# Layer 3 up to its first quarter: one product for both logits, grams and the first inversion placed among the values

**Profiler page.** One profiled execution on the slowest core, in us unless ns is written; L12 is line 12 of the kernel. 1 busy time (PEld: TensorE's weight loads), 2 busy tenths in 40 slices (PEclk: granted clock), 3 DMA queues, 4 the chain that ended last, 5 costly groups with the idle time before them and its releaser, 6 DMA issues.

```text
span 2826.6 us, 39680 instructions
## 1 busy us (share of the span) xinstructions
PE 2538.6 (90%) x14024; PEld 1618.7 (57%) x14024; DVE 1832.2 (65%) x3690; ACT 1325.4 (47%) x3394; POOL 1238.9 (44%) x1120
## 2 busy tenths in 40 slices
PE   6787799999999999988999999999998787888888
PEld 3475355555555555554456666666555556676766
DVE  5777466776777767655787777776664463656633
ACT  4575524334344343334456666664453323455442
POOL 2553267777677776762572333331000451233331
PEclk8899899999999999988999999999998886899998
DMA  4463300000000000007512222221101342212113
GB/s 168 145 205 113 100 1 1 1 1 1 1 1 1 1 1 1 1 1 218 117 53 67 68 68 67 61 65 44 31 1 39 109 136 64 58 42 55 40 43 97
DMA packets 187476, 161.37 MB, mean 57 GB/s; under 512 B 98784, under 2 KB 165792, under 8 KB 186464
## 3 DMA queue, kind: packets, MB, share of 16 engines
q1 hardware_dynamic: 164496, 92.80, 12.1%
q0 software_dynamic: 22784, 66.05, 7.5%
HBM read 129.03 MB, written 59.51 MB: 67 GB/s over the span
## 4 chain that ended last, share of the span: by engine, by line
PE 43%; DVE 6%; ACT 3%; issue 1%; DMA 1%; POOL 1%; SPq 0%; POOLq 0%; DVEq 0%; ACTq 0%
PE bank L65 37%; PE bank L2095 4%; ACT L3306 1%; DVE work L3367 0%; ACT weights_odd L3034 0%; DVE weights_odd L3415 0%; DVE weights_odd L3417 0%; DVE work L3415 0%; DVE work L3199 0%; DVE weights_even L3367 0%; DVE work L3566 0%; DVE work L2051 0%; PE bank L2981 0%; PE bank L668 0%; DMA chunk_grams<-work 0%
## 5 line engine op out<-in xcount | busy, mean ns | idle before, releaser
L1531 POOL TENSOR_TENSOR work<-work 128x512 f32<-128x512 f32 x384 | 488.9, 1273 | 299.9 <-DVE work L1523 280.2
L65 PE MATMUL bank<-work 64*128 64x256 f32 (+5 forms) x4384 | 585.7, 350 | 26.6 <-ACT work L3345 7.6
L65 PE MATMUL bank<-weights_odd,normed_channels 128*128 128x512 f32 (+3 forms) x1152 | 518.7, 559 | 53.2 <-DVE work L1523 52.7
L65 PEld LDWEIGHTS bank<-work 64*128 64x128 f32 (+4 forms) x4384 | 410.5, 170 | 226.7 <-issue 144.8
L1523 DVE TENSOR_TENSOR work<-bank,work 128x512 f32<-128x512 f32 x360 | 244.4, 686 | 112.8 <-PE bank L65 101.5
L2065 ACT ACTIVATE work<-bank,work 128x256 f32<-128x256 f32 x512 | 235.5, 472 | 141.8 <-DVE work L2051 141.7
L65 PEld LDWEIGHTS bank<-weights_odd,normed_channels 128*128 128x128 f32 x1152 | 185.6, 196 | 180.1 <-DVE work L1523 99.4
L1598 ACT ACTIVATE work<-bank,work 128x256 f32<-128x256 f32 x256 | 118.8, 469 | 295.3 <-DVE work L1585 295.1
L2051 DVE TENSOR_REDUCE work<-bank 128x2 f32<-128x512 f32 x256 | 164.6, 684 | 141.5 <-PE bank L65 141.3
L595 POOL DMA_INDIRECT weights_even<-in_L_Wx,expert_slots x112 | 111.7, 997 | 324.8 <-PE bank L668 259.3
L65 PE MATMUL bank<-work,weights_odd 128*128 128x512 f32 (+2 forms) x520 | 198.9, 504 | 24.6 <-ACT work L3331 10.3
(11 more groups left out here) (343 smaller groups left out, 4423.6 us busy)
## 6 DMA issues: line engine op xcount, KB each, us to landing
filter_matrices<-in_L_filters SPq DMA_DIRECT2D x24, 512.0 KB, 8.4
work<-filter_matrices SPq DMA_DIRECT2D x16, 768.0 KB, 5.8
weights_even<-noted_rows SPq DMA_DIRECT2D x56, 132.0 KB, 2.8
noted_rows<-in_empty SPq DMA_DIRECT2D x11, 660.0 KB, 9.7
noted_rows_in<-in_empty SPq DMA_DIRECT2D x8, 660.0 KB, 10.2
weights_odd<-noted_rows_in SPq DMA_DIRECT2D x40, 132.0 KB, 2.2
work<-token_rows SPq DMA_DIRECT2D x16, 256.0 KB, 3.3
token_rows_out<-in_zeros SPq DMA_DIRECT2D x6, 640.0 KB, 20.9
```

What stands on the lines that cost most here:

```text
L65: return pe.matmul(out, lhsT, rhs, start=first, stop=last, skip_group_check=True)
L1531: gp.tensor_tensor(self.sum_of(p), self.sum_of(p), self.product_of(p), ALU.add).then_inc(s["l1_add"], 1)
```

**Old kernel.**

- median of 3 runs: 2835.57 us (2833.21 to 2839.99)
- the profiled execution: 2828.4 us, span 2826.6 us, mean granted clock 0.937
- PE busy: 2538.6 us (90%), 14024 instructions
- DVE busy: 1832.2 us (65%), 3690 instructions
- ACT busy: 1325.4 us (47%)
- POOL busy: 1238.9 us (44%)
- PE's granted clock by 40ths of the span, the last ten: 8 8 8 6 8 9 9 9 9 8 (tenths)

**Computes.**

```python
q = _short_conv(x @ Wq.T, conv_q); k = _short_conv(x @ Wk.T, conv_k); v_direct = _short_conv(x @ Wv.T, conv_v)
beta = sigmoid(x @ Wb.T)
A = where(tri_strict, -(kb @ k^T), 0)                   # a chunk's gram, 32 x 32
T = solve_triangular(eye - A, eye, lower=True)          # the inversion
u = T @ (v * beta); w = T @ kb
...                                                     # recurrence over the chunks
local_s, local_m, local_l = _fir(v_direct, fir_s), _fir(v_direct, fir_m), _fir(v_direct, fir_l)
probs = softmax((einsum('bld,hpd->blhp', x, gate_w) + gate_b) / temp)    # path logits: 4 heads x 5 paths
o = probs[0] * local_s + probs[1] * local_m + probs[2] * local_l + probs[3] * delta_out + probs[4] * v_direct
# experts
logits = x @ Wg                                         # router logits: 8 experts
top_vals, top_idx = top_k(softmax(logits), 2)
loc = cumsum(onehot(flat_idx)) - 1; keep = loc < C      # counts give each token its slot
```

**Patch.**

- Router logits and path logits come from one product of 28 columns a tile, in two banks of 16 tiles; the 32 + 32 products of 20 columns are gone.
- Counts are made in slots 0 and 1 (before 1 and 3), the betas in slots 0 and 1 (before 5 and 8).
- The first quarter's grams stand together in slots 4 and 5 (before 2 and 3 for one group, 6 and 7 for the other), with two banks in turn and eight SBUF places; a group goes out in four transfers over all heads instead of sixteen.
- The first inversion runs on VectorE in slots 6 to 9, ten steps a slot, ahead of the filters.
- The zeros of the diagonal tiles come from a memset on VectorE after the filters, instead of four transfers after the sums. The SyncE queue issues diagonals and the next triangles before the expert weights.
- Four of the eight token transposes for the experts move into slots 5 to 8.
- Memory is laid out anew for this.

```diff
@@ vector_softmax
+        if sources is not None:
+            width = self.width // len(sources)
+            for i, source in enumerate(sources):
+                last = v.tensor_copy(by_expert(self.logit[:, i * width:(i + 1) * width]), source)
+            last.then_inc(s["route"], 1)
...
-V_BETAS = {5: range(0, GROUPS // 2), 8: range(GROUPS // 2, GROUPS)}
+V_BETAS = {0: range(0, GROUPS // 2), 1: range(GROUPS // 2, GROUPS)}
...
@@ tensor_logits
-        self.router.tensor_logits(pe, on, g)
+        s = self.k.sem
+        on.wait_ge(s["l3_small"], self.SMALL)
+        on.wait_ge(s["ln_done"], GROUPS * self.n + g + 1)
+        if g == GROUPS // 2:
+            on.wait_ge(s["l3_taps"], 6)
+        for t in range(TPG * g, TPG * (g + 1)):
+            last = mm(pe, self.routed(t // L3_HALF)[:, t % L3_HALF, :], self.k.xn[:, t * P:(t + 1) * P], self.Wgp)
+        if g == GROUPS - 1:
+            last.then_inc(s["logits"], 1)
...
-    def tensor_paths(self, pe, on, half):
...
@@ banks
-        self.b_front, self.b_gram, ... = b[0], b[1], ...
+        self.b_front, self.b_gram, ... = b[0], (b[1], b[4]), ...
-        self.b_path, self.b_count, self.b_gates = b[4], b[7], b[4]
+        self.b_route, self.b_count, self.b_gates = (b[4], b[7]), (b[1], b[4]), b[4]
...
-    def sync_zeros(self, sp, on):
...
+    def vector_zeros(self, v, on):
+
+        self.done(on, "l3_fir_mm", FIR_MM, L3_STRIPS - 1, "odd")
+        v.memset(self.diag, 0.0).then_inc(self.k.sem["l3_setup"], 1)
...
@@ tensor_block_gates
         on.wait_ge(s["l3_probs"], 36)
+        on.wait_ge(s["route"], self.router.at + self.COUNTED)
+        self.front_done(on, "l3_front_act", FRONT_ACT, GPQ - 1, ("gram", L3_H - 1))
...
@@ scalar_front, the copy of a gram
-            m = L3_H * g + h
+            uses = L3_H * (g - GPQ) + h
             self.front_done(on, "l3_front_mm", FRONT_MM, g, ("gram", h))
-            if m >= 2:
-                on.wait_ge(s[f"landed{3 + h % 2}"], self.LANDED + 16 * L3_CPT * (m // 2))
-            a.activation(self.gram[h % 2], self.b_gram[:, :], ACT.Copy).then_inc(done, 1)
+            if uses >= 2:
+                on.wait_ge(s[f"landed{3 + h % 2}"], self.LANDED + self.GRAMS * (uses // 2 + 1))
+            dst = self.gram[h % 2] if n >= 0 else cols(self.gated, L3_H * g + h)
+            a.activation(dst, self.b_gram[h % 2 if n < 0 else 0][:, :], ACT.Copy).then_inc(done, 1)
...
@@ sync_diagonals
-        on.wait_ge(s["landed7"], self.LANDED + self.ZEROS)
+        on.wait_ge(s["l3_setup"], self.SETUP + 3)
...
@@ the slots
-    EARLY = ((1,), (4, 5), (6, 7), (8, 9)), ((0,), (1,), (3,), (4,), (5,), (6, 7), (8, 9), ())
+    EARLY = (0,), (1,), (3,), (4,), (5,), (6, 7), (8, 9), ()
+    EARLIER = {0: ((0, (1,)),), 1: ((0, (4, 5)),), 2: ((1, (1,)),), 3: ((1, (4, 5)),), 4: ((0, (6, 7, 8, 9)),), 5: ((1, (6, 7, 8, 9)),)}
...
-    COUNTS = (1, 3)
+    COUNTS = (0, 1)
-    STAGES = (10, 11, 12, 13, 15, 17, 19, 21)
+    STAGES = (5, 6, 7, 8, 10, 11, 13, 15)
...
@@ vector
         for slot in range(self.FIRST):
-            if slot in (0, 3):
-                for _ in paths:
+            if slot in (0, 5):
+                for _ in self.vector_paths(v, on, slot // 5):
                     pass
-                paths = self.vector_paths(v, on, slot // 3)
             for f in self.front_steps(-1, slot):
                 self.vector_front(v, on, *f)
-            next(paths, None)
-            next(paths, None)
-            for _ in range(3):
+            for _ in range((0, 5, 6, 6, 12)[min(slot, 4)]):
                 next(route, None)
             if slot == V_SLOTS - 1:
                 self.vector_block_gates(v, on)
             if 0 <= slot - V_SLOTS < L3_STRIPS:
                 self.vector_filter(v, on, slot - V_SLOTS)
-            for _ in range(4 * (slot >= self.INVERT_FIRST)):
+            for _ in range(10 * (slot >= 6) - 6 * (slot >= V_SLOTS)):
                 next(first, None)
         for _ in chain(first, route):
             pass
+        self.vector_zeros(v, on)
         self.vector_unit(v, on, False)
...
@@ sync
+        self.sync_betas(sp, on)
         for j in range(GPQ):
             self.sync_grams(sp, on, 0, j)
-        self.sync_betas(sp, on)
         self.sync_triangles(sp, on, 0)
...
         self.sync_inverses(sp, on, 0)
-        on.wait_ge(s["landed6"], self.LANDED + self.BETAS + 16)
+        self.sync_diagonals(sp, on, 0)
+        self.sync_triangles(sp, on, 1)
         for e in range(2):
             self.sync_weights(sp, on, e)
-        self.sync_zeros(sp, on)
-        self.sync_diagonals(sp, on, 0)
         for n in range(3):
             self.sync_place(sp, on, n)
-        self.sync_triangles(sp, on, 1)
```

More of the change, by code:

```diff
@@ L2396 @@
 V_ACT = tuple(x for s in range(V_SLOTS) for x in [("silu", s)] * (s < GROUPS) +
-              [("tokens", s - 2, 0), ("tokens", s - 2, 1)] * (s >= 2) +
-              [("beta", g) for g in V_BETAS.get(s - 1, ())])
+              [("beta", g) for g in V_BETAS.get(s, ())] +
+              [("tokens", s - 2, 0), ("tokens", s - 2, 1)] * (s >= 2))
 FIR_MM = ("even", "odd")
@@ L2401, with by_front @@
 L3_SUMS = L3_BLOCK * L3_BLOCKS // GW
[L2402 to L2408, removed]
+def by_front(early, late, last=()):
+    of = lambda fronts, parts: tuple((what, g) for n in fronts for what, kind in parts for g in [n + GPQ * (kind == "k")] if 0 <= g < GROUPS)
+    return of(range(-GPQ, 0), early) + of(range(-GPQ, 0), last) + of(range(GPQ), early + last) + of(range(GPQ, GROUPS), late + last)
 GRAMS = tuple((("gram", h), "k") for h in range(L3_H))
 EARLY_ACT = tuple((what + " " + n, n) for what, n in (("silu", "q"), ("square", "q"), ("silu", "k"), ("square", "k"), ("ln", "q"), ("root", "q"),
-                                                      ("ln", "k"), ("root", "k"))) + GRAMS
+                                                      ("ln", "k"), ("root", "k")))
 LATE_ACT = (("copy q", "q"), ("copy k", "k")) + EARLY_ACT
@@ L2416 @@
 LATE_DVE = tuple(((n, j), n) for n in "qk" for j in range(L3_CONV)) + EARLY_DVE
-FRONT_MM = by_front((("q", "q"), ("k", "k"), ("norm q", "q"), ("norm k", "k"), ("gate q", "q"), *GRAMS))
-FRONT_ACT = by_front(EARLY_ACT, LATE_ACT)
+MM_PARTS = (("q", "q"), ("k", "k"), ("norm q", "q"), ("norm k", "k"), ("gate q", "q"))
+FRONT_MM = by_front(MM_PARTS, MM_PARTS, GRAMS)
+FRONT_ACT = by_front(EARLY_ACT, LATE_ACT, GRAMS)
 FRONT_DVE = by_front(EARLY_DVE, LATE_DVE)
@@ L2498, in __init__ @@
         self.conv_w = [c[:, i * L3_CONV:(i + 1) * L3_CONV] for i in range(3)]
-        self.Wp, self.row = take(L3_NP), take(L3_H * (L3_PATHS + 2))
+        self.Wgp, self.row = take(EXPERTS + L3_NP), take(L3_H * (L3_PATHS + 2))
         self.consts = take(3 * P + 2 * L3_BLOCK + 3 * TILES)
@@ L2519, in __init__ @@
         self.is_first, self.row_gate = [[a[:, 2 * i:2 * i + 2] for i in range(4)] for a in self.kept]
-        self.Wg, self.probs, self.block_gates = take(EXPERTS), take(TILES * L3_NP), take(GW)
+        self.probs, self.block_gates = take(TILES * L3_NP), take(GW)
         self.gate_b, self.log_t = self.row[:, 0:L3_NP], self.row[:, L3_NP:L3_NP + L3_H]
@@ L2541, in __init__ @@
         self.strip = [a.rearrange("p (c w) -> p c w", c=L3_WIDE) for a in work.ring(L3_RING, L3_WIDE * L3_FIRS_OUT * L3_BLOCK)]
-        work.take(2 * GW)
+        self.tri = work.take(L3_CHUNK ** 2)
         kk1 = work.take(TPQ * P)
[L2544 to L2550, removed]
+        squares, self.scaled = [[self.gated[:, (3 * i + j) * GW:(3 * i + j + 1) * GW] for j in range(3)] for i in range(2)]
+        self.taps = [*taps_qk, self.product[:, 0:GW]]
+        behind = Arena(k.work, work.at, at + P // 2 * L3_BLOCKS)
+        self.u, self.w = behind.take(TPQ * P), behind.take(TPQ * P)
+        self.diag, self.S, self.s = behind.take(TPQ * L3_H * P), behind.ring(2), behind.ring(2)
+        behind = Arena(k.work, at + P // 2 * L3_BLOCKS, at)
+        self.inv, self.products = behind.take(L3_CHUNK ** 2), behind.take((L3_CHUNK - 1) ** 2)
         self.q, self.kk = [q0, behind.take(TPQ * P)], [kk0, kk1, behind.take(TPQ * P)]
@@ L2653, in vector_unit @@
     def vector_unit(self, v, on, first):
-        s, at = self.k.sem, self.SETUP + 2 * (not first)
+        s, at = self.k.sem, self.SETUP + 3 * (not first)
         inv = self.inverse_memory(0 if first else 1)[1]
         if not first:
-            self.done(on, "l3_fir_mm", FIR_MM, L3_STRIPS - 1, "odd")
+            on.wait_ge(s["l3_sum_mm"], L3_SUMS)
         v.memset(inv, 0.0).then_inc(s["l3_setup"], 1)
@@ L2776, in tensor_count @@
         on.wait_ge(s["route"], r.at + 18)
[L2777 to L2780, removed]
+        if which == 1:
+            on.wait_ge(s["l3_probs"], 1)
+        chosen, b = (r.first, r.second)[which], self.b_count[which]
+        mm(pe, b[:, 0:W], self.earlier, chosen)
+        mm(pe, b[:, W:2 * W], self.all_ones, chosen).then_inc(s["l3_count_mm"], 1)
     def vector_route(self, v, on):
@@ L2784, in vector_route @@
         W = r.width
```

(63 more changed lines are left out.)

58 lines of the change are left out of this document (22 added, 36 removed).

**After the run.** Change in run time: -1.9%.

The changed kernel takes 2780.77 us (median of 8 runs, 2774.27 to 2789.88) against 2833.92 us (8 runs, 2826.18 to 2839.99): ratio 0.9812, 95% interval 0.9794 to 0.9829, so about 53 us less, 48 to 58. The forecast of 2808 us (2796 to 2822) had the direction and about half of the size.

A forecast was written before the change was run, and what follows sets the result against it. TensorE was taken to set the pace, with pauses from other engines, between layer 3's last LayerNorm and the first u and w products. Savings of 4 + 8.3 + 3 + 12.4, about 28 us, gave 2808 us, range 2796 to 2822.

The forecast's parts named there:

- LayerNorm and values, without the new pause: Last LayerNorm of layer 3 through the values: 19 us from logits and grams, most of it lost to idling.
- the new pause ahead of the filters: Before the first filter: TensorE idles some 20 us for the gates' copy behind the inversion, leaving 3 to 5 us gained.
- the filter stage: Filters: 8.3 us of waits for VectorE's products go, plus 3 us from moved transposes and shorter gram pauses.
- The logits: Router and path logits: one product for both drops 64 gate products, 9 us of TensorE.
- The gram waits: TensorE's waits for ScalarE's gram copies: own banks and places for the first quarter save about 10 of 16.4 us.
- The diagonals: Before the first u and w products: the 12.4 us wait for diagonal blocks goes whole through VectorE's earlier memset.

The follow-up runs named there:

- the execution whose LayerNorm ran at the same clock: Changed kernel with the first quarter's inversion left almost out, one element a row: 2772.5 us, ratio 0.9800 to the kernel before.
- small inversion: First quarter's inversion cut to one element a row: in the changed kernel 2772.5 us (ratio 0.9800), in the kernel before 2817.6 us (0.9952).

**Why the prediction had the direction and half of the size.**

**Main cause.** The kernel is about 53 us faster because of two things. First, TensorE gets through LayerNorm and values sooner: in the changed kernel with the inversion put back among the filters, the first filter starts 97.9 us after the LayerNorm's first product, against 123.8 us in the kernel before, 25.9 us less. About 7 us of that is the merged product for both logits and 9 to 12 us the two banks and eight places for the grams, each measured by undoing it; the rest was not separated. Second, the zeros come from VectorE's memset while the sums still run: with transfers after the sums put back, the gap from the last sum to the first u product went from 2.1 to 13.1 us. In the profiled executions the change saves 12.5 us there. Together these are 38 of the 39 us that the traces show between the start of layer 3's LayerNorm and its first u product. The moved inversion adds nothing to that: with it back in the filter slots the stretch up to the last filter took 191.9 us, against 192.2.

What the prediction counted, and what the two profiled executions show:

| Part | counted | in the traces |
|---|---|---|
| LayerNorm and values, without the new pause | 19 us less | 25.9 us less |
| the new pause ahead of the filters | 15 us given back | 19.6 us more |
| the filter stage | 11.3 us less | 20.5 us less |
| last sum to first u product | 12.4 us less | 12.5 us less |
| ahead of the LayerNorm, and behind the first u product | nothing | 3.7 and 5.0 us less |
| all | 28 us less | 47.9 us less |

Of the 20 us missing, the filter stage is 9, the part outside 9, and the first two rows together 2. The timed medians are 5 us further apart than the profiled executions.

**What failed: waits were priced at their own length, and the slower products behind them at nothing.** From the filter stage the prediction took 8.3 us of waits and 3 us for moved transposes and shorter gram pauses, 11 in all; the stage lost 20.5. The waits were 9.8 us of that. Busy time fell by 10.7 us, of which four moved transposes are 2.6; the 8 us that remain are the clock, 0.88 instead of 0.80. The 256 products of the 16 filter strips alone took 41.5 us before and 36.6 after, by their rows in the timeline. With the inversion put back in the filter slots of the changed kernel they took 40.2 us, and the stage 94.0 us at a clock of 0.82, with 22.2 us of waits. With the inversion nearly left out of the kernel before they took 38.0 us, and the stage fell from 95.1 to 81.5 us at 0.83. So the move of the inversion brought most of these 8 us: with it put back the stage was busy 71.8 us, against 65.1. The values show the same: their 80 long products took 45.5 us before and 39.2 after, and the waits among them fell from 14.9 to 4.5 us. The prediction named the clock for the one pause of 12.4 us and left it out where several pauses of 3 to 5 us stood in the middle of products. What fixes the clock of a stage is not settled: the sum of its waits does not, since 10.2 us of waits went with 0.83 in one kernel and 9.5 us with 0.88 in another. The Trainium skill says in "TensorE: Matmul & The Clock Gate", section "HAM oscillation — how this bites in real kernels", that DMA waits between short bursts of products bring the array back to the lower clock, so that each next burst starts slow. The trace agrees, here for waits on other engines: 3.72 us for the first strip after the pause of 19.5 us and 2.04 us for a later one; and in the kernel before 2.04 us for a strip ahead of waits of 3.4 and 0.7 us and 3.72 us for the one behind them.

**The logits, counted at 9 us: nearly right.** Made a second time in the changed kernel, the 64 gate instructions cost the values 7.2 us and the total of the profiled execution 7.1. The count priced half of them by a row of 40 that took 7.0 us, 0.175 us each, while 32 of the same kind took 3.65 us elsewhere, 0.114 each. The merged product is free: eight instructions take 0.97 us with 28 columns and took 0.95 us with 8.

**The gram waits, counted at 10 us: the size came out by luck.** TensorE's waits for gram copies fell from 16.4 us to 11.6, by 4.8 and not by 10. But with one bank and two places put back for the first quarter's grams, the values took 12.2 us longer than in the execution whose LayerNorm ran at the same clock: 3.5 us of waits and 8.7 us of busy time. LayerNorm and values together took 9.1 us longer than in the changed kernel. The wait was priced too high, and the slow and separate bursts of products around it were not priced.

**The diagonals, 12.4 us whole: right**, 12.5 in the two traces, 11.0 with the part put back alone.

**The pause ahead of the filters, some 20 us: right**, 19.5 us, and 1.9 us with a small inversion. The copy of the gates came at 2208.2 and not at 2213; 3.7 of these 5 us are the earlier start of layer 3.

**Given back and traded.** The sum counted the moved inversion as a gain of 8.3 us among the filters against a loss of about 15. With it put back, the filters grew by 19.4 us and the 19.6 us ahead of them went, so the trade was even.

**The part outside.** Of the 47.9 us between the two profiled spans, 3.7 lie before layer 3 and 5.0 behind its first u product, where TensorE's work is the same. The first is within chance: over the eight profiled executions of this study the start of layer 3's LayerNorm spreads from 2091.5 to 2098.6 us. For the second that isn't settled: the part behind the first u product took 480 and 481 us in the kernel before and in its form with a small inversion, 474 to 477 us in four forms of the changed kernel, and 479 and 481 us in two others. The timed medians are 53 us apart and the profiled executions 48, because the one of the kernel before, at 2828.4 us, was below its median.

**Open.** Of the 25.9 us up to the first filter, the logits are about 7 and the gram banks and places 9 to 12, while the transposes moved in cost 2.4. The remaining 9 to 12 us (earlier counts and betas, keys in other slots, and the clock with them) were not separated. One piece of it can be seen: the first 16 products of the values took 9.72 us in the kernel before and 7.07 in the changed one.

**What to carry to other kernels.**

A wait in the middle of products is worth its own length plus the slower products behind it: read the granted clock beside the waits, stage by stage, and price the busy time at the clock that the stage will have; here that was nearly as much as the waits themselves (8 us beside 9.8 in the filter stage). Moving a long chain of small operations ahead of what waits for it only trades one wait for another unless something else runs there meanwhile; ask where the chain's end is needed first, and what smaller result (here the copy of the gates) stands behind it in the same queue. Work that lies ahead of such a chain counts one for one even where its own engine idles later.

**What the runs showed of the hardware.**

VectorE took the inversion in the order of its program, behind the gates, and that set its start at 2178.1 us. The triangles and betas were fetched from 2170.5 and 2170.9 us on and landed 3.2 and 3.4 us after their issue, so they were there at about 2174 to 2175. VectorE had stood 19.5 us, up to 2174.9, before one sum for ScalarE's exponential, and had the gates to finish first: the order cost the inversion 3 to 4 us, not 19.5, because for most of the stand there were no triangles to work on. In the Trainium skill, "TensorE: Matmul & The Clock Gate", section "Architectural detail: the array is 16× 32×32, not 1× 128×128", VectorE is called strictly first in, first out. The trace agrees as far as it goes: the inversion, whose operands had landed, begins only behind the last gate operation.

I had not expected the clock to fall without a pause. The first u and w products of the changed kernel follow the sums within 2.1 us. In windows of TensorE (length, busy, clock):

```profile
2296.00:2306.00 10.00, 9.02 (x122) 0.97 0.49 158
2306.00:2316.00 10.00, 10.00 (x71) 0.50 0.01 2
2316.00:2326.00 10.00, 10.00 (x56) 0.50 0.05 14
```

The engine is busy all of the time with products of 32 and 128 columns and is granted 0.50, its 1.2 GHz level. The kernel before, which has its 12.4 us pause ahead of these products, is granted 0.50 behind it too, from 2348 to 2368 us. Over the first 80 us from the first u product TensorE was busy 75.7 us at a clock of 0.72 before and 76.5 us at 0.69 after. Removing the pause therefore brought its length back and no clock. No run here tells which property of these products does it.
